# Running the experts between two halves of the shared MLP, with attention spread over all three

**Profiler page.** How to read it: one execution, slowest core, us unless ns; L and a number is a source line. 1 busy time by engine, 2 the same in 40 slices (tenths; PEclk the granted TensorE clock), 3 DMA queues, 4 the chain that set the end, 5 groups by cost and what they waited for, 6 DMA issues and landing times.

```text
span 1819.4 us, 31858 instructions; the slowest of 8 cores (1775.4 to 1819.4 us)
## 1 busy us (share of the span) xinstructions
PE 1488.2 (82%) x11870; PEld 675.0 (37%) x11970; DVE 610.7 (34%) x1102; ACT 878.3 (48%) x807; POOL 370.1 (20%) x317
## 2 busy tenths in 40 slices
PE   1465877677889999999899988988989898989852
PEld 1242222222223333333233444545444444445452
DVE  5652454454531223333322113122222223133243
ACT  2454766445777667767665132324142333323253
POOL 3441000000000000001200022332323232322452
PEclk9865999888999999999999998979889898989855
DMA  4462675544893223324154286999999999995655
GB/s 128 100 139 75 151 149 116 128 105 88 186 158 74 70 70 44 50 31 54 34 87 135 82 145 124 166 168 172 170 169 159 185 166 173 167 144 97 94 92 96
DMA packets 152660, 215.78 MB, mean 119 GB/s; under 512 B 21559, under 2 KB 115767, under 8 KB 150464
## 3 DMA queue, kind: packets, MB, share of 16 engines
q0 software_dynamic: 85632, 148.73, 51.3%
q1 hardware_dynamic: 58560, 63.97, 11.9%
q10 hardware_dynamic: 8320, 1.05, 0.4%
HBM read 270.04 MB, written 158.33 MB: 235 GB/s over the span
## 4 chain that ended last, share of the span: by engine, by line
PE 71%; DVE 13%; issue 6%; ACT 5%; DMA 2%; POOL 1%; another core or an unknown queue 1%; DVEq 0%; POOLq 0%; ACTq 0%; SPq 0%
PE p_f L1537 16%; PE p_sc L1672 14%; PE p_f L1566 8%; PE p_sc L1703 4%; PE p_f L1703 4%; PE p_sc L1583 4%; PE p_pv L1597 4%; DVE hT L1256 3%; ACT Pt L1348 3%; PE p_pv L1672 2%; PE p_sm L1601 2%; PE p_f L1640 2%; PE p_sm L1672 2%; DVE sum_t L1222 2%; PE p_pv L1703 1%
## 5 line engine op out<-in xcount | busy, mean ns | idle before, releaser
L1348 ACT ACTIVATE Pt<-p_sc,bias 128x2048 bf16<-128x2048 f32 x256 | 503.7, 1967 | 256.7 <-PE p_sc L1583 250.4
L1537 PE MATMUL p_f<-xnT,gring 128*128 128x512 bf16 x1408 | 359.7, 403 | 37.0 <-DVE accT L1009 23.2
L1537 PEld LDWEIGHTS p_f<-xnT,gring 128*128 128x128 bf16 x1408 | 129.8, 102 | 220.7 <-issue 106.2
L1672 PE MATMUL p_sc<-xT,wG 128*128 128x0 bf16 x1216 | 163.1, 265 | 44.7 <-DVE hT L1256 22.2
L1256 DVE TENSOR_TENSOR hT<-sg,p_sc 128x512 bf16<-128x512 bf16 x152 | 104.4, 687 | 252.6 <-PE p_sc L1672 171.2
L566 POOL DMA_INDIRECT out<-y,idxS x80 | 125.3, 1567 | 283.8 <-issue 151.8
L1566 PE MATMUL p_f<-Dw,hS 128*128 128x512 bf16 x704 | 167.0, 383 | 0.1
L1672 PE MATMUL p_sc<-xT,wU 128*128 128x0 bf16 x1216 | 154.0, 257 | 6.9 <-issue 6.9
L1394 ACT ACTIVATE xT<-p_f 128x1024 bf16<-128x1024 bf16 x80 | 81.6, 1024 | 159.8 <-PE p_f L1640 144.1
L412 POOL DMA_DIRECT2D gring<-sw_gate x22 | 19.6, 891 | 623.8 <-PE p_f L1537 516.4
L515 POOL DMA_INDIRECT xg<-xn,idxG x80 | 81.0, 1012 | 312.2 <-PE p_f L1640 284.3
(11 more groups left out here) (268 smaller groups left out, 1554.8 us busy)
## 6 DMA issues: line engine op xcount, KB each, us to landing
wG<-w_gate POOLq DMA_DIRECT2D x8, 2816.0 KB
wU<-w_up POOLq DMA_DIRECT2D x8, 2816.0 KB
wD<-w_down POOLq DMA_DIRECT2D x8, 2816.0 KB
gring<-sw_gate POOLq DMA_DIRECT2D x22, 512.0 KB, 7.3
gring<-sw_up POOLq DMA_DIRECT2D x22, 512.0 KB, 9.1
kept_g<-zeros SPq DMA_DIRECT2D x4, 2816.0 KB, 11.6
kept_u<-zeros SPq DMA_DIRECT2D x4, 2816.0 KB, 11.5
kept_d<-zeros SPq DMA_DIRECT2D x4, 2816.0 KB, 13.2
```

The costliest lines, as they stand in the source:

```text
L1348: s.activation(Pt[st % 2][:, :], p_sc[:, :], AF.Exp, scale=0.125, bias=bias[:]).then_inc(act_done, 1)
L1537: mm = t.matmul(p_f[m][:, :], gring[k % 3][:, w0:w0 + 128], xnT[:, kc * T + tg * 512: kc * T + tg * 512 + 512], start=(kc == 0), stop=(kc ...
L1672: mm = t.matmul(pb[m].shape_from_register(sh_blk), w[b][:, c * FE + cf * 128: c * FE + cf * 128 + 128], xTu(u)[:, x0:x0 + 512].shape_from_ ...
```

**Old kernel.**

| what | value |
|---|---|
| median of 3 runs | 1829.02 us (1821.31 to 1850.74) |
| profiled execution, own time | 1821.19 us |
| its span, slowest core | 1819.4 us (cores 1775.4 to 1819.4) |
| TensorE busy | 1488.2 us, 82% |
| ScalarE busy | 878.3 us, 48% |
| VectorE busy | 610.7 us, 34% |
| granted TensorE clock, all cores | 0.886 to 0.896 |
| exponential of one attention step (ScalarE) | 1967 ns, x256 |
| silu of 512 columns (ScalarE) | 597 ns |
| multiply of 512 columns (VectorE) | 687 ns |
| DMA engines busy, 1250 to 1550 us | 1.01 of the window |

**Task.**

```python
xn = layernorm(x)                                   # 2048 x 1024 per core
# attention: 16 heads; every projection goes through 32 harmonics (basis, then amp * cos(phase))
# shared MLP: hidden width 2816;  8 experts: hidden width 1408, top 2 of 8 per token
logits = xn @ gate_w.T
topk_w, topk_i = top_k(softmax(logits), 2)
combine[t, topk_i] = topk_w / (topk_w.sum() + 1e-20) * 2.5
expert_out[e] = (silu(xn @ w_gate[e]) * (xn @ w_up[e])) @ w_down[e]
y = sum_e combine[:, e] * expert_out[e]
out = x + attention(xn) + y + (silu(xn @ sw_gate) * (xn @ sw_up)) @ sw_down
```

**Patch.** The order becomes: half the shared MLP (tokens 0 to 1023) with 96 attention steps, the eight experts with 120, the other half of the shared MLP with 40, then the overflow visits. Only half of `xnT` stays on chip; the other half goes to DRAM and comes back. All weights pass through four slots of equal size. An expert has room for 640 tokens, in blocks of 256 and 384 and five down tiles; there are six overflow visits of 512. During the experts, gate and up use two PSUM banks, because attention holds the other six. Rows of an empty place are left out of the scatter, and the clearing of `kept` in DRAM is gone. The first half's sums are written to `out` and read back in the third phase, where attention's share is added.

```diff
-MAIN_T = 8
-OV = 4
+MAIN_T = 5
+CAP = MAIN_T * 128
+BLK = ((0, 256), (256, 384))
+OV = 6
 OV_T = 4
+STEPS_A = 96
+STEPS_B = 120
...
+    a += merge(down, [("XT", 0, t) for t in range(MAIN_T)], 12, 6, starts_group)
+    part, st = with_steps(a, 0, STEPS_A, state)
+    seq += part
+    b = []
+    for u in range(E):
+        for blk in range(2):
+            for c in range(NFM):
+                b += [("EG", u, blk, c), ("EU", u, blk, c)]
+        for t in range(MAIN_T):
+            b += [("ED", u, t, 0), ("ED", u, t, 1)]
+            if u + 1 < E:
+                b.append(("XT", u + 1, t))
+    part, st = with_steps(b, st, STEPS_A + STEPS_B - st, state)
+    seq += part
+    c = shared_products(1)
+    c = merge(c, [("RX", i, d) for i in range(8) for d in range(2)], 8, 4, starts_group)
+    part, st = with_steps(c, st, NSTEP - st, state)
...
+    W = [at(f"W{b}", [128, NC8 * FE], BF16, W0 + 22528 * b) for b in range(4)]
...
     def bank_of(it):
+        if it[0] in ("G", "EG", "PX"):
+            return 0
+        if it[0] in ("U", "EU", "OH", "R"):
+            return 1
...
+    place = {wt: (n % 4, n // 4 + 1) for n, wt in enumerate(weights)}
...
+            for u in range(E):
...
+                for m in "GUD":
+                    keep((m, u))
+                if u + 1 < E:
+                    gathers(u + 1)
+                nxt = weights.index(("D", u)) + 2
+                reload(weights[nxt])
+                reload(weights[nxt + 1])
...
+                for t in range(MAIN_T):
+                    scatter(tile0(u) + t)
+                reload(weights[nxt + 2])
...
+                elif it[0] in ("G", "EG"):
+                    wide = 512 if it[0] == "G" else BLK[it[2]][1]
+                    s.wait_ge(pe_done, M["pe", "item", it])
+                    if gate_before is not None:
+                        s.wait_ge(vec_done, M["vec", "evac", gate_before])
+                    gate_before = it
+                    C.up("tanh", it)
+                    s.activation(tanh_t[:, 0:wide], p_f[0][:, 0:wide], AF.Tanh, scale=0.5
+                                 ).then_inc(act_done, 1)
...
+                elif it[0] in ("EG", "EU"):
+                    kind, u, blk, c = it
+                    m = 0 if kind == "EG" else 1
+                    wt = (kind[1], u)
+                    first, wide = BLK[blk]
...
+                    if c == 0 and blk == 0:
+                        loaded(wt)
+                    for kc in range(NC8):
+                        w0 = kc * FE + c * 128
+                        x0 = kc * CAP + first
+                        mm = t.matmul(p_f[m][:, 0:wide].shape_from_register(sh_blk),
+                                      in_slot(wt)[:, w0:w0 + 128],
+                                      xT[u % 2][:, x0:x0 + wide].shape_from_register(sh_blk),
+                                      start=(kc == 0), stop=(kc == NC8 - 1))
```

More of the change, by code:

```diff
@@ L54, in tile0 @@
     return u * MAIN_T if u < E else E * MAIN_T + (u - E) * OV_T
[L57 to L103, removed]
-                break
-    plan[NSTEP] = down(3)
-    plan[NSTEP].insert(2, ("R", 3))
-    return plan
@@ new lines, in shared_products, with shared_down, merge @@
+def shared_products(h):
+    return [(m, h, p, c, k) for p in range(2) for c in range(NFM) for k in range(2)
+            for m in ("G", "U")]
+def shared_down(h):
+    return [("D", 8 * h + i, d, part) for i in range(8) for d in range(2) for part in range(3)]
+def merge(base, extra, first, gap, fits):
+    out, k = [], 0
+    for n, it in enumerate(base):
+        if k < len(extra) and n >= first + k * gap and fits(it):
+            out.append(extra[k])
+            k += 1
+        out.append(it)
+    return out + extra[k:]
@@ new lines, in starts_group, with cost_of, with_steps @@
+def starts_group(it):
+    return it[0] in ("G", "EG", "XT", "RX", "R") or (it[0] == "D" and it[3] == 0) or \
+        (it[0] == "ED")
+def cost_of(it):
+    if it[0] in ("G", "U"):
+        return 1.75
+    if it[0] == "D":
+        return (1.75, 1.75, 1.3)[it[3]]
+    if it[0] in ("EG", "EU"):
+        return 0.9
+    return {"ED": 2.4, "XT": 0.5, "RX": 0.3, "R": 0.9}.get(it[0], 0.3)
+def with_steps(items, first, count, state):
+    total = sum(cost_of(it) for it in items)
+    gap = total / count
+    out, at, done = [], gap, 0
+    t = 0.0
+    for n, it in enumerate(items):
+        if state["r"] is not None and starts_group(it):
+            state["wait"] -= 1
+            if state["wait"] <= 0:
+                out.append(("R", state["r"]))
+                state["r"] = None
+        out.append(it)
+        t += cost_of(it)
+        while done < count and t >= at - 1e-6 and it[0] in ("G", "EG", "D", "XT", "ED"):
+            st = first + done
+            if st:
+                out.append(("V", st - 1))
+                if st % 64 == 0:
+                    state["r"], state["wait"] = st // 64 - 1, 4
+            out.append(("S", st))
+            done += 1
+            at += gap
+            if t >= at:
+                break
+    assert done >= count - 1, (done, count)
+    return out, first + done
@@ new lines, in make_seq @@
+def make_seq():
+    seq = []
+    state = {"r": None, "wait": 0}
+    a = shared_products(0)
+    a = merge(a, [("PX",)], PX_AT, 1, starts_group)
+    a = merge(a, [("OH", j) for j in range(NT // 2)], OH_AT, OH_GAP, starts_group)
+    down = shared_down(0)
+    a += merge(down, [("XT", 0, t) for t in range(MAIN_T)], 12, 6, starts_group)
[15 more added lines that the diff above has]
+    part, st = with_steps(c, st, NSTEP - st, state)
+    seq += part
+    while st < NSTEP:
+        seq += [("V", st - 1), ("S", st)]
+        st += 1
+    last = shared_down(1)
+    seq += last[:2] + [("V", NSTEP - 1)] + last[2:6]
+    seq += last[6:18] + [("R", 3)] + last[18:]
+    return seq
@@ L115, in __init__ @@
         self.at = {}
+        self.full = False
     def __getitem__(self, key):
-        return self.at.get(key, 1)
+        return self.at[key] if self.full else 1
 class Count:
@@ new lines, in build_once @@
+    ntil = at("ntil", [128, NTILE], I32, 6240)
+    idxWG = at("idxWG", [128, OV], I32, 6496)
+    idxO = at("idxO", [128, E], I32, 6528)
+    nblk = at("nblk", [128, 2 * E + OV], I32, 6560)
+    A0 = 6912
+    rk4 = at("rk4", [128, T], BF16, A0)
+    A = [at(f"A{qb}", [128, 4 * 512], BF16, A0 + 4096 + 4096 * qb) for qb in range(NTG)]
+    Pt = [at(f"Pt{b}", [128, 2048], BF16, A0 + 20480 + 4096 * b) for b in range(2)]
+    U = at("U", [128, 4 * 512], BF16, A0 + 28672)
+    sum_t = at("sum_t", [128, 512], F32, A0 + 32768)
@@ new lines, in build_once @@
+    tanh_t = at("tanh_t", [128, 512], F32, A0 + 34816)
+    silu_t = at("silu_t", [128, 512], F32, A0 + 36864)
+    resO = at("resO", [128, T], BF16, A0 + 38912)
+    X0 = A0 + 43008
+    xo = [at(f"xo{b}", [128, D], F32, X0 + 4096 * b) for b in range(2)]
+    N0 = X0 + 8192
+    xnT = at("xnT", [128, NC8 * NHALF], BF16, N0)
+    H0 = N0 + 16384
+    hS = at("hS", [128, NFS * NHALF], BF16, H0)
+    W0 = H0 + 45056
+    W = [at(f"W{b}", [128, NC8 * FE], BF16, W0 + 22528 * b) for b in range(4)]
+    L0 = W0 + 4 * 22528
@@ new lines, in build_once @@
+    sg = [at(f"sg{b}", [128, 512], BF16, A0 + 34816 + 1024 * b) for b in range(2)]
+    P2, P3 = W0 + 2 * 22528, W0 + 3 * 22528
+    x_t = [at(f"x_t{b}", [128, D], F32, P2 + 4096 * b) for b in range(4)]
+    hi_t = [at(f"hi_t{b}", [128, D], BF16, P2 + 16384 + 2048 * b) for b in range(2)]
+    basoT = at("basoT", [128, NC8 * HARM], BF16, P2 + 20480)
+    basq = at("basq", [128, NC8 * HARM], BF16, P2 + 20992)
+    basvg = at("basvg", [128, NC8 * 48], BF16, P2 + 21504)
+    xnU = at("xnU", [128, NC8 * NHALF], BF16, P3)
@@ new lines, in build_once @@
+    loT = [at(f"loT{b}", [128, D], BF16, P3 + 16384 + 2048 * b) for b in range(2)]
+    bask4 = at("bask4", [128, NC8 * 128], BF16, P3 + 20480)
+    ph_t = at("ph_t", [128, D], F32, H0)
+    am_t = at("am_t", [128, D], F32, H0 + 4096)
+    cw_t = at("cw_t", [128, D], F32, H0 + 8192)
+    wful = at("wful", [128, D], BF16, H0 + 12288)
+    lo_t = [at(f"lo_t{b}", [128, D], BF16, H0 + 14336 + 2048 * b) for b in range(2)]
+    xf_t = [at(f"xf_t{b}", [128, D], F32, H0 + 22528 + 4096 * b) for b in range(2)]
@@ new lines, in sync, with residual_rows @@
+            e.dma_start(xnT_h[:, :], xnU[:, :]).then_inc(xnU_sent, 16)
+            e.wait_ge(pe_done, M["pe", "S", 8])
+            e.dma_start(out_h[NHALF:T, :], x_h[NHALF:T, :]).then_inc(rest_sent, 16)
+            def residual_rows(phase, i, last):
+                n = xo_of[phase, i]
+                b = n % 2
+                if n >= 2:
+                    e.wait_ge(out_sent[b], 16 * (n // 2))
+                row = slice(i * 128, (i + 1) * 128)
+                e.dma_start(xo[b][:, :], (x_h if phase == "A" else out_h)[row, :]
+                            ).then_inc(xo_in[b], 16)
@@ new lines, in sum_rows, with last_of @@
+            def sum_rows(phase, i, last):
+                n = xo_of[phase, i]
```

(284 more changed lines are left out.)

1021 lines of the change are left out of this document (409 added, 612 removed).

**Outcome.** New time over old: 1.0952, so slower.

The kernel became slower: 2015.93 us, the median of 10 runs (1991.13 to 2135.8), against 1839.88 us for the kernel before (median of 10 runs). The ratio is 1.0952, 95% interval 1.0882 to 1.1021.

What follows compares the result with a forecast made beforehand. TensorE was taken to bound the kernel where the change acts. Prologue 200, shared phases 705, experts with attention 760 and tail 130 summed to 1,795, stated as 1,800 us, range 1,730 to 1,885 us.

Steps and rivals of the forecast that it cites:

- 25 us more: Expert phase: weights for the next up product can be loaded only once this expert's are spent, adding 25 us.
- The way to the other side that the prediction named: Expert phase: exponential before tanh in nearly every second pair, late up weights 10 us an expert; phase 850, kernel 1,890 us.
- 21 to 22 us a visit: Tail: scatters of dead rows no longer move data, so six visits take 130 us against 102 for four.
- 200 us up to the first attention step: Prologue before the first attention step: about 200 us before, taken as unchanged.
- 705 us for both halves of the shared MLP: Shared phases: 840 us before, 146 us of attention leaves; with 16 small products some 705 us stay.
- 70 us for 176 gate and up pairs: Expert phase: narrow gate products outrun tanh and multiply on two banks; 0.4 us wait for 176 pairs.
- its bad case: Expert phase: 1.97 us exponential on ScalarE precedes a tanh in nearly every second pair; with late weights, kernel 1,890 us.
- the expected gain: Expert phase: dead expert work saved and idle time filled by attention, mostly handed back by narrow pairs and two visits.
- 75 us of dead work: Experts: nearly empty second block, three dead down tiles and three transposed tiles per expert go, saving about 75 us.
- 760: Expert phase in us: 496 expert work, 146 attention, 70 pair waits, 25 late weights, with 3 to 4% for lower clock.
- 519 with the lower clock: Experts' own work: about 62 us full-rate per expert, 496 in all, before 3 to 4% for lower clock.
- 146: Attention products moved from the shared phases into the expert phase: 120 of 256 steps, 146 of 312 us busy.

**Why the prediction was wrong.**

The prediction was 1,800 us, with a range of 1,730 to 1,885 us and "faster" as the likeliest outcome; the kernel is 9.5% slower, at 2,001 us in the profiled execution.

**The main cause is a ring of result buffers one short, behind a queue full of weights.** An expert's fifth down tile needs the buffer of its first, and the first tile's scatter was issued behind two weight loads of the same queue, so that it landed 42 us after its issue. VectorE waited 148 us for scatters, TensorE 131 us for VectorE. With a fifth buffer alone the ratio to the kernel before fell from 1.095 to 1.034 and the expert phase from 957 to 826 us; with four buffers and only the down weights' load moved behind the scatters it fell to about 1.02 and VectorE's wait to 5.5 us. The step that failed is the term "25 us more", which stood for weights that can be loaded only late. It asked when the next product gets its weights, and no product waited for them. It did not ask what stands behind the weights in the queue, nor count five tiles against four buffers, both of which the diff shows; that wait alone was 131 us. The way to the other side that the prediction named put 850 us on the expert phase, by the exponential ahead of tanh and late up weights; the time went beyond it for another reason.

**The tail.** The prediction took 21 to 22 us a visit, because dead rows' scatters no longer move data. They do not (DMA was busy 4% of the last 160 us), yet a visit takes 26 us as before, since its time is hand-overs between the engines: over the six visits TensorE waited 37 us for VectorE's products of gate and up and 16 us for gathers. A scatter without rows still takes GpSimd 1.54 us to issue, ahead of the next gather. Six visits take 160 us against 130 predicted and 102 before; with four visits and the fifth buffer the kernel took 1838.85 us, 48 us less than with six.

**The shared phases held.** The prediction gave 200 us up to the first attention step and 705 us for both halves of the shared MLP. They took 165 and 716, 24 us less together.

**The narrow pairs.** 70 us for 176 gate and up pairs whose products are short against tanh and multiply: the waits ahead of these products for VectorE's two evacuations were 93 us in the change and 85 with the fifth buffer. The mechanism was right, and the measured waits are a fifth to a third larger. They are not all new: the kernel before had 41 us of such waits from its first expert to its end. Part of it is the order that the prediction had kept for its bad case: a tanh does stand behind an exponential. The chain of waits with the fifth buffer, in the block of 384 columns behind an attention step, shows it:

```profile
942.71 1.83 ACT Pt L1545
...
944.64 0.50 ACT tanh_t L1554
...
945.30 0.56 DVE silu_t L1319
...
946.00 1.08 PE p_f L1796 x8
```

The exponential, tanh and multiply lie end to end and the next gate product begins after them, 3.3 us after the exponential began. Making the first block 512 wide and leaving the second almost empty did not help: the kernel came out 3 to 4% slower (1941.14 and 1968.7 us against 1886.88). Two almost empty pairs and an attention step still took 4.78 us, at the lower clock level, where two of 256 columns took 5.06.

**Where the expected gain went.** The kernel with the fifth buffer shows the rest. Its expert phase has 682 us of TensorE work, of which attention's products are 148, so that the experts' own work is 534 us, against 609 before: 75 us of dead work did go, as predicted, though at a granted clock of 0.95 against 0.90, which may account for part. But TensorE's idle time in the phase rose from 68 us (677 less 609) to 144 us (826 less 682), which gives all of it back. Beside the 85 us ahead of gate and up products, 33 us of that are waits for VectorE's copies of the transposed tiles (22.0 and 10.8), for which the prediction had no term. In its terms, the phase took 826 us against 760: the experts' work 534 against 519 with the lower clock, attention 148 against 146, the waits at the pairs 85 against 70, late weights nothing against 25, and 59 us of other waits, the 33 among them, against nothing. Two more visits take another 48, and the wait for the read-back behind the last scatter 16.6 us.

With the fifth buffer and four visits the new order is 0.8% slower than the old one (1.0055 to 1.0101), some 14 us, and that kernel still has a wait of 18.1 us for the read-back. Without it the two orders would be about level, an estimate: no run had both four visits and the load behind the scatters.

**What to carry to other kernels.**

Before counting work, count each ring of buffers against the tiles that pass between two releases, and for every release that is a DMA write down what was issued ahead of it on its queue: a small transfer behind two large ones takes their time. If a release that someone waits for shares the queue with a load that nobody needs soon, issue the load after it; here that was worth more than another buffer (about 1865 us against 1887). A buffer only moves the point where the late landing is waited for, so look for the next one who waits. A pair of products that is handed over through two PSUM banks beside attention has a time that empty columns hardly lower (4.78 us against 5.06 for two), and visits without rows cost their hand-overs in full (24 to 26 us each).

**What the runs showed of the hardware that was not expected.**

- An adding scatter of 512 KB took 42.24 us from issue to landing behind two loads of weights (2816 KB each as bf16) that are converted from float32 on the way. Another, with two such loads issued within 2 us behind it, had landed after at most 6.06 us.
- The granted clock was lower where TensorE waited more: 0.90 in the expert phase with the wait for the scatters and 0.95 without it, for nearly the same work (691 and 682 us busy). With the first block 512 wide, the granted clock fell from 0.97 to its lower level (0.52) after TensorE had gone from full products, 43.04 us busy of 50, to almost empty ones, 14.64 us busy of 25.
